# State space scan: one of four output products on GpSimd, and other numbers of buffers around it

## The chip, the cores and the metric

The kernel runs on one core of a Trainium2 chip. The time is the device time in microseconds (us) of one execution; lower is better. The core has five engines that run their own programs in order and wait for each other through semaphores: TensorE (PE: matmuls, into the banks of PSUM), VectorE (DVE), ScalarE (ACT), GpSimd (POOL) and SyncE (SP, which starts transfers). "PEld" in the profile is the loading of weights into TensorE.

## What is computed

The kernel is a network of eight layers on an x of 8 x 256 x 128. The change is in the seventh, a state space layer (batch and time together are 2048 columns, 128 channels stand on the partitions):

```python
x_dt = u @ W_xdt.T + b_xdt
dt = softplus(x_dt @ W_dt.T + b_dt)
Bt = u @ W_B.T + b_B            # 16 states
Ct = u @ W_C.T + b_C
# for each time step t, with A = -exp(A_log):
A_bar = exp(dt_t[:, :, None] * A)
h = A_bar * h + dt_t[:, :, None] * B_t[:, None, :] * u_t[:, :, None]
y_t = sum(h * C_t[:, None, :], axis=-1) + D * u_t
```

## The kernel before

The function `state_space` cuts the 2048 columns into 4 chunks (`NC`) of 512 (two sequences of 256 each), and each chunk into the 16 states (`NS`): 64 units, numbered g = 16 c + n. For one unit, all on tiles of 128 x 512 in f32:

- TensorE spreads the row B of state n over the 128 partitions (`spread_b`, into two banks in turn, `B_BANK`) and the row C (`spread_c`, two banks, `C_BANK`), each by one matmul with a matrix that picks the row.
- ScalarE copies the spread B from PSUM to SBUF (`b_in`, tile Bs, four places, `RING`) and makes the scan's factor exp(dt A) straight into PSUM (`factor`, two banks, `A_BANK`).
- GpSimd multiplies Bs with dt u (tile Bu, four places).
- VectorE runs the recurrence over time as one scan (tile h, two places), then the product of h with the spread C in PSUM (tile hc, four places).
- TensorE adds the hc of the 16 states up in a bank (`Y_BANK`), by a matmul with the identity, in f32: two passes, shown as two instructions. This matmul is called the total below.

The order on each engine is written out by hand. TensorE runs, in iteration g, the spread of B for g+3, the spread of C for g+2 (which waits for the hc of unit g, as that frees the bank), and the total of g:

```python
if g + 3 < UNITS:
    spread_b(g + 3)
if g + 2 < UNITS:
    spread_c(g + 2)
e.wait_ge(hc_ready, g + 1)
```

ScalarE runs `b_in(g + 1)` and then `factor(g)`; the factor of g waits for the scan of g-2, whose bank it takes. VectorE runs the scan of g (when factor and Bu are there) and the hc of g. Between them the work for the next chunk is laid: on TensorE after n = 3 (rows for dt, B and C) and n = 7, on ScalarE at n = 6 to 13 (six pieces), on VectorE at n = 9, 10 (two operations), 12 and 14 (dt, dt u and the skip), and at n = 2 the add of the finished chunk to x.

Of the kernel before, what the change touches and what calls it, by code (L numbers as in the profile page):

```python
# [9 lines left out]
ALU = mybir.AluOpType  # L10
# [7 lines left out]
CW = 512  # L18
# [1348 lines left out]
def state_space(nc, k):  # L1367
# [3 lines left out]
    with ctx:  # L1371
# [8 lines left out]
        one_of = sb("one_of", [6 * NS, 2 * NS])  # L1380
        pick = sb("pick", [6 * NS, 2 * NS, 128], BF16)
        Bs, Bu = sb("Bs", [128, RING, CW]), sb("Bu", [128, RING, CW])
        h, hc = sb("h", [128, 2, CW]), sb("hc", [128, RING, CW])
        set_up, picked, A_step, pick_ready, restart = sem("set_up"), sem("picked"), sem("A_step"), sem("pick_ready"), sem("restart")
        xdt_mm, xdt_ready, dt_mm, bc_mm, v_ready, neg_ready = sem("xdt_mm"), sem("xdt_ready"), sem("dt_mm"), sem("bc_mm"), sem("v_ready"), sem("neg_ready")
        ex_ready, log_ready, dt_ready, dtu_ready = sem("ex_ready"), sem("log_ready"), sem("dt_ready"), sem("dtu_ready")
        bc_ready, hi_ready, rest_ready, mid_ready, mid_moved, parts_ready = sem("bc_ready"), sem("hi_ready"), sem("rest_ready"), sem("mid_ready"), sem("mid_moved"), sem("parts_ready")
        b_mm, c_mm, bs_ready, ab_ready, bu_ready = sem("b_mm"), sem("c_mm"), sem("bs_ready"), sem("ab_ready"), sem("bu_ready")
        h_ready, hc_ready, y_mm, zd_ready, x_done = sem("h_ready"), sem("hc_ready"), sem("y_mm"), sem("zd_ready"), sem("x_done")
        B_BANK, C_BANK, A_BANK, Y_BANK = 0, 2, 4, 6  # L1390
        UNITS = NC * NS

        def wait(e, s, v):
            if v > 0:
                e.wait_ge(s, v)

        def after_first(a):

            return a.rearrange("p (b t) -> p b t", t=T)[:, :, 1:T]

        def rows_bank(c):

            return k.bank[A_BANK if c == 0 else Y_BANK + c % 2]

        def steps_bank(c):

            return k.bank[A_BANK + 1 if c == 0 else Y_BANK + c % 2]

        with nc.Block() as block:
            @block.gpsimd  # L1410
            def _(e):
                e.memset(one[:, :], 1.0).then_inc(set_up, 1)
                e.memset(one_of[:, :], 0.0).then_inc(picked, 1)
                for s in range(3):
                    e.wait_ge(picked, s + 1)
                    e.affine_select(out=one_of[:, :], in_=one_of[:, :], compare_op=ALU.not_equal, fill=1.0,
                                    base=-2 * NS * s, pattern=[[-1, 2 * NS]], channel_multiplier=1).then_inc(picked, 1)
                e.wait_ge(picked, 4)

                def lowest(c):  # L1420
                    e.wait_ge(mid_ready, c + 1)
                    wait(e, c_mm, (c - 1) * NS)
                    e.tensor_tensor(parts[LOWEST, c % 2, :], bc_rest[HIGH, :], bc_mid[HIGH, :], ALU.subtract).then_inc(parts_ready, 1)

                lowest(0)
                e.wait_ge(parts_ready, 1)
                for c in range(NC):
                    for n in range(NS):
                        g = c * NS + n
                        if n == 13 and c + 1 < NC:  # L1430
                            e.wait_ge(bu_ready, g)
                            lowest(c + 1)
                            e.wait_ge(parts_ready, c + 2)
                        e.wait_ge(bs_ready, g + 1)
                        e.wait_ge(dtu_ready, c + 1)
                        wait(e, h_ready, g - RING + 1)
                        e.tensor_tensor(Bu[:, g % RING, :], Bs[:, g % RING, :], dtu[:, c % 2, :], ALU.mult).then_inc(bu_ready, 1)  # L1437

            @block.tensor
            def _(e):  # L1440
                ln.pe(e)

                def rows_x(c):
# [12 lines left out]

                e.wait_ge(ln.z_ready, 1)
                rows_x(0)
                rows_bc(0)
                e.wait_ge(ln.z_ready, 2)  # L1460
                steps(0)
                e.wait_ge(pick_ready, 1)
                e.wait_ge(ln.z_ready, NC)

                def spread_b(g):

                    c, n = g // NS, g % NS
                    if n == 0:
                        e.wait_ge(parts_ready, c + 1)
                        e.wait_ge(mid_moved, c + 1)  # L1470
                    wait(e, bs_ready, g - 1)
                    e.matmul(k.bank[B_BANK + g % 2][:, :], pick[:, n, :], parts[:, c % 2, :], start=True, stop=True).then_inc(b_mm, 1)

                def spread_c(g):

                    c, n = g // NS, g % NS
                    wait(e, hc_ready, g - 1)
                    e.matmul(k.bank[C_BANK + g % 2][:, :], pick[:, n + NS, :], parts[:, c % 2, :], start=True, stop=True).then_inc(c_mm, 1)

                spread_b(0)  # L1480
                spread_c(0)
                spread_b(1)
                spread_c(1)
                spread_b(2)
                e.wait_ge(v_ready, 1)
                for g in range(UNITS):
                    c, n = g // NS, g % NS
                    if g + 3 < UNITS:
                        spread_b(g + 3)
                    if g + 2 < UNITS:  # L1490
                        spread_c(g + 2)
                    e.wait_ge(hc_ready, g + 1)
                    e.matmul(k.bank[Y_BANK + c % 2][:, :], k.ident[:, :], hc[:, g % RING, :], start=(n == 0),  # L1493
                             stop=(n == NS - 1)).then_inc(y_mm, 1)
                    if c + 1 < NC:
                        if n == 3:
                            rows_x(c + 1)
                            rows_bc(c + 1)
                        if n == 7:
                            steps(c + 1)  # L1500

            @block.scalar
            def _(e):
# [34 lines left out]
                def b_in(g):  # L1538
                    e.wait_ge(b_mm, g + 1)
                    wait(e, bu_ready, g - RING + 1)  # L1540
                    e.activation(Bs[:, g % RING, :], k.bank[B_BANK + g % 2][:, :], ACT.Copy).then_inc(bs_ready, 1)  # L1541

                def factor(g):
                    c, n = g // NS, g % NS
                    e.wait_ge(dt_ready, c + 1)
                    wait(e, h_ready, g - 1)
                    e.activation(after_first(k.bank[A_BANK + g % 2][:, :]), after_first(dt[:, c % 2, :]), ACT.Exp,  # L1547
                                 scale=k.A[:, n:n + 1]).then_inc(ab_ready, 1)

                x_in(0)  # L1550
# [5 lines left out]
                e.wait_ge(A_step, 2)  # L1556
                e.wait_ge(restart, 1)
                b_in(0)
                for g in range(UNITS):
                    c, n = g // NS, g % NS  # L1560
                    if c + 1 < NC:
                        if n == 6:
                            x_in(c + 1)
                        if n == 7:
                            bc_in(c + 1)
                        if n == 8:
                            high_in(c + 1)
                        if n == 11:
                            mid_in(c + 1)
                        if n == 12:  # L1570
                            exponential(c + 1)
                        if n == 13:
                            logarithm(c + 1)
                    if g + 1 < UNITS:
                        b_in(g + 1)
                    factor(g)

            @block.vector
            def _(e):
# [46 lines left out]
                steps_in(0)  # L1626
                e.wait_ge(v_ready, 1)
                e.wait_ge(xdt_ready, 1)
                e.memset(k.psum[:, A_BANK:A_BANK + 2, :].rearrange("p a (b t) -> p (a b) t", t=T)[:, :, 0:1], 0.0).then_inc(restart, 1)
                middle(0)  # L1630
                steps_out(0)
                e.wait_ge(restart, 1)
                for g in range(UNITS):
# [12 lines left out]
                    if n == 14:  # L1646
                        skip(c)
                    e.wait_ge(ab_ready, g + 1)
                    e.wait_ge(bu_ready, g + 1)
                    wait(e, hc_ready, g - 1)  # L1650
                    e.tensor_tensor_scan(h[:, g % 2, :], k.bank[A_BANK + g % 2][:, :], Bu[:, g % RING, :], 0.0,  # L1651
                                         ALU.mult, ALU.add).then_inc(h_ready, 1)
                    e.wait_ge(h_ready, g + 1)
                    e.wait_ge(c_mm, g + 1)
                    wait(e, y_mm, g - RING + 1)
                    e.tensor_tensor(hc[:, g % RING, :], k.bank[C_BANK + g % 2][:, :], h[:, g % 2, :], ALU.mult).then_inc(hc_ready, 1)  # L1656
                add(NC - 1)


# [627 lines left out]
```

## Time and profile before

| | us |
|---|---|
| median of three runs | 1260.41 (1257.14 to 1264.54) |
| the profiled execution | 1260.12 |
| its span, first to last instruction | 1258.3 |
| TensorE busy | 992.4 (79%) |
| VectorE busy | 980.7 (78%) |
| ScalarE busy | 730.2 (58%) |
| GpSimd busy | 287.8 (23%) |

The busy shares are of the whole program, whose stages have different limits; what the change touches runs from about 840 to 1000 us. The mean granted clock of TensorE over the span is 0.882 of its full 2.4 GHz. Stretches show as 1.00 (2.4 GHz), as 0.50 (1.2 GHz), or as a mean of the two.

### The profile page before, as it was taken

To read this page: it belongs to the slowest core of one execution; us is meant where nothing else is said; L and a number is where in the kernel's file an instruction comes from. 1 tells how busy PE (TensorE), PEld (TensorE's weight loads), DVE (VectorE), ACT (ScalarE), POOL (GpSimd) and SP (SyncE) were. 2 spreads that over 40 slices of the span, in tenths; PEclk is the share of its full clock that TensorE was granted. 3 is DMA by queue.
4 is the path that set the end of the run, shared out by engine and by line. 5 is a ranking of instruction groups with operands and counts; after the bars stand their busy time and mean duration, and the time that the engine had idled before them with its cause. 6 is when DMAs were issued, how large, how long until landed. Compare 5 with 4: busy or idle time off the path is not lost. (4 is left out here: it accounts for less than half of the span.)

```text
span 1258.3 us, 21794 instructions
## 1 busy us (share of the span) xinstructions
PE 992.4 (79%) x7001; PEld 600.9 (48%) x7001; DVE 980.7 (78%) x3588; ACT 730.2 (58%) x1175; POOL 287.8 (23%) x359
## 2 busy tenths in 40 slices
PE   7799984788888999644588889877777756898876
PEld 3357752133333777311366667632222224777665
DVE  3668895866633788695899999828999779999993
ACT  4477766044456777543466766656555555666763
POOL 1010005000001000034023232226555522223231
PEclk8999996579999999986789889898988966988989
DMA  8000003332200000000000000000000000000001
GB/s 212 1 1 1 1 0 83 95 52 45 35 2 1 1 1 0 1 0 0 1 2 2 2 2 2 1 1 1 1 0 1 1 1 1 2 2 2 2 2 35
DMA packets 29353, 18.71 MB, mean 15 GB/s; under 512 B 2859, under 2 KB 28220, under 8 KB 29244
## 3 DMA queue, kind: packets, MB, share of 16 engines
q1 hardware_dynamic: 26072, 14.74, 5.5%
q10 hardware_dynamic: 3172, 2.62, 0.7%
q8 instruction: 55, 0.90, 0.3%
q14 instruction: 54, 0.44, 0.1%
HBM read 12.96 MB, written 4.19 MB: 14 GB/s over the span
## 5 line engine op out<-in xcount | busy, mean ns | idle before, releaser
L1801 PEld LDWEIGHTS psum<-paired,onehot 128*64 128x64 f16 x2048 | 119.8, 208 | 31.1 <-DVE onehot L2178 16.6
L1801 PE MATMUL psum<-paired,onehot 128*64 128x64 f16 x2048 | 123.1, 288 | 11.8 <-ACT paired L1921 7.1
L992 ACT ACTIVATE P<-psum 128x1024 f32<-128x1024 f32 x64 | 65.5, 1024 | 100.9 <-PE psum L1039 100.9
L2035 POOL TENSOR_TENSOR WG<-WG,G 128x512 f32<-128x512 f32 x64 | 81.0, 1286 | 159.3 <-DVE share L2158 96.9
L1775 PE MATMUL psum<-zT,key_inT 128*64 128x128 f32 x1024 | 93.2, 352 | 18.6 <-ACT sims L1877 12.5
L670 ACT ACTIVATE h<-psum,smallT 128x512 f32<-128x512 f32 x128 | 84.6, 687 | 26.8 <-PE psum L135 26.4
L1144 DVE TENSOR_REDUCE m<-psum 128x2 f32<-128x512 f32 x128 | 81.2, 684 | 24.2 <-PE psum L1018 21.9
L782 DVE TENSOR_TENSOR hl<-h,hh 128x512 fp32r<-128x512 f32 x128 | 82.8, 689 | 22.0 <-ACT hh L678 19.0
L1775 PEld LDWEIGHTS psum<-zT,key_inT 128*64 128x64 f32 x1024 | 80.8, 183 | 37.4 <-ACT sims L1877 14.9
L1437 POOL TENSOR_TENSOR Bu<-Bs,dtu 128x512 f32<-128x512 f32 x64 | 82.0, 1286 | 59.1 <-ACT Bs L1541 49.6
L678 ACT ACTIVATE hh<-h 128x512 fp32r<-128x512 f32 x128 | 75.8, 627 | 30.6 <-DVE h L777 30.3
L1921 ACT ACTIVATE paired<-rows 64x1024 f32<-64x1024 f32 x64 | 67.6, 1056 | 39.9 <-DVE rows L2174 38.8
L2089 DVE FIND_INDEX8 topi<-tops,sims 128x8 uint32<-128x32 f32 x512 | 83.1, 184 | 0.0
L1651 DVE TENSOR_TENSOR_SCAN h<-psum,Bu 128x512 f32<-128x512 f32 x64 | 77.8, 1216 | 6.2 <-ACT psum L1547 4.1
L777 DVE TENSOR_TENSOR h<-psum,h 128x512 f32<-128x512 f32 x128 | 82.0, 682 | 0.6 <-PE psum L615 0.6
L1493 PE MATMUL psum<-hc,ident 128*128 128x512 f32 x128 | 75.8, 678 | 1.3 <-DVE hc L1656 1.3
L1018 PE MATMUL psum<-slots 48*128 48x256 bf16 x256 | 53.4, 323 | 27.6 <-DVE m L1144 19.0
L1054 PE MATMUL psum<-P,Vh 128*32 128x256 f32 x512 | 71.7, 403 | 3.9 <-ACT P L992 2.9
L2178 DVE TENSOR_TENSOR onehot<-low_no,lowT 128x4096 f16<-128x4096 f16 x32 | 71.9, 2284 | 0.0
L1811 PE MATMUL psum<-low_part_of,ident 128*128 128x256 f16 x128 | 46.6, 483 | 31.6 <-ACT low_part_of L1929 31.6
L135 PE MATMUL psum<-hh,w2h 128*128 128x512 f32 x128 | 61.8, 483 | 9.8 <-DVE hl L782 9.8
L117 DVE TENSOR_TENSOR zT<-psum,rstd 128x512 f32<-128x512 f32 x32 | 22.0, 687 | 57.3 <-ACT rstd L110 57.3
(298 smaller groups left out, 2265.4 us busy)
## 6 DMA issues: line engine op xcount, KB each, us to landing
slots<-attention_parts SPq DMA_DIRECT2D x32, 96.0 KB
attention_parts<-parts ACTq DMA_DIRECT2D x18, 128.0 KB, 4.0
slots<-attention_parts SPq DMA_DIRECT2D x32, 64.0 KB
xin<-in_L_attn_a_x_dram SPq DMA_DIRECT2D x4, 256.0 KB, 4.4
w<-in_L_ffn_w_dram SPq DMA_DIRECT2D x1, 1024.0 KB, 5.6
key_out<-in_L_ffn_key_out_dram SPq DMA_DIRECT2D x2, 512.0 KB
slots<-attention_parts SPq DMA_DIRECT2D x32, 32.0 KB
out_dram<-xout SPq DMA_DIRECT2D x4, 256.0 KB, 2.9
```

What stands on the lines that cost most here:

```text
L670: e.activation(h[:, x, s, :], k.bank[j % 4][:, :], ACT.Relu, bias=k.b1[:, j:j + 1]).then_inc(h_ready, 1)
L678: e.activation(hh[:, x % RING, s, :], h[:, x, s, :], ACT.Copy).then_inc(hh_ready, 1)
L777: e.tensor_tensor(h[:, x, s, :], k.bank[W0 + x % 2][:, :], h[:, x, s, :], ALU.mult).then_inc(hw_ready, 1)
L782: e.tensor_tensor(hl[:, x % RING, s, :], h[:, x, s, :], hh[:, x % RING, s, :], ALU.subtract).then_inc(hl_ready, 1)
L1144: e.tensor_reduce(m[:, g // 8, h:h + 2], k.bank[g % 2].rearrange("p (a t) -> p a t", a=2), AX.X, ALU.max)\
L1437: e.tensor_tensor(Bu[:, g % RING, :], Bs[:, g % RING, :], dtu[:, c % 2, :], ALU.mult).then_inc(bu_ready, 1)
L1493: e.matmul(k.bank[Y_BANK + c % 2][:, :], k.ident[:, :], hc[:, g % RING, :], start=(n == 0), stop=(n == NS - 1)).then_inc(y_mm, 1)
L1651: e.tensor_tensor_scan(h[:, g % 2, :], k.bank[A_BANK + g % 2][:, :], Bu[:, g % RING, :], 0.0, ALU.mult, ALU.add).then_inc(h_ready, 1)
L1775: mm = e.matmul(k.bank[A0 + t % 2][r * LOW:(r + 1) * LOW, j * 128:(j + 1) * 128], k.key_inT[:, (4 * t + j) * LOW:(4 * t + j + 1) * LOW], t ...
L1801: mm = e.matmul(k.psum[h * LOW:(h + 1) * LOW, O0 + 2 * q + i // 8, i % 8 * 4 * HI:(i % 8 + 1) * 4 * HI], onehot[:, a, :, n], paired[:, :, ...
L2035: e.tensor_tensor(WG[:, :, quarter], WG[:, :, quarter], G[:, p % 2, :, quarter], ALU.mult).then_inc(wg_ready, 1)
L2089: i = e.max_index(topi[:, w, t * PH + h, :], tops[:, w, t * PH + h, :], sims[:, t, g:g + NK])
```

## The change

Units with g % 4 == 1 are done another way: ScalarE copies their spread C from PSUM into SBUF (`c_in`, one place, Cs), and GpSimd makes their hc from that copy (`read_out`), behind its Bu of unit g+2. Their total is issued one iteration later, behind that of the next unit. The spread of C for g+2 then waits for ScalarE's copy where unit g is one of these. PSUM's banks are dealt out anew: one for B's spread, two for C's, three for the scan's factor (`FACTORS`). h has four places. ScalarE runs its copies of B two units ahead of the factor in place of one. The rows and steps of the first chunk go to the banks of the totals.

```diff
-        h, hc = sb("h", [128, 2, CW]), sb("hc", [128, RING, CW])
+        h, hc, Cs = sb("h", [128, RING, CW]), sb("hc", [128, RING, CW]), sb("Cs", [128, CW])
...
-        B_BANK, C_BANK, A_BANK, Y_BANK = 0, 2, 4, 6
+        B_BANK, C_BANK, A_BANK, Y_BANK = 0, 1, 3, 6
+        FACTORS = 3
...
+        def on_pool(g):
+            return g >= 0 and g % 4 == 1
+        def by_pool(g):
+            return (g + 3) // 4
+        def by_dve(g):
+            return g + 1 - by_pool(g)
...
+                def read_out(g):
+                    e.wait_ge(cs_ready, by_pool(g))
+                    e.wait_ge(h_ready, g + 1)
+                    if g >= RING:
+                        e.wait_ge(y_mm, g - RING + 2)
+                    e.tensor_tensor(hc[:, g % RING, :], Cs[:, :], h[:, g % RING, :], ALU.mult).then_inc(hc_pool_ready, 1)
...
                         e.tensor_tensor(Bu[:, g % RING, :], Bs[:, g % RING, :], dtu[:, c % 2, :], ALU.mult).then_inc(bu_ready, 1)
+                        if on_pool(g - 2):
+                            read_out(g - 2)
...
-                    wait(e, bs_ready, g - 1)
-                    e.matmul(k.bank[B_BANK + g % 2][:, :], pick[:, n, :], parts[:, c % 2, :], start=True, stop=True).then_inc(b_mm, 1)
+                    wait(e, bs_ready, g)
+                    e.matmul(k.bank[B_BANK][:, :], pick[:, n, :], parts[:, c % 2, :], start=True, stop=True).then_inc(b_mm, 1)
...
-                    wait(e, hc_ready, g - 1)
+                    if on_pool(g - 2):
+                        e.wait_ge(cs_ready, by_pool(g - 2))
+                    elif g >= 2:
+                        e.wait_ge(hc_ready, by_dve(g - 2))
...
-                    e.wait_ge(hc_ready, g + 1)
-                    e.matmul(k.bank[Y_BANK + c % 2][:, :], k.ident[:, :], hc[:, g % RING, :], start=(n == 0),
-                             stop=(n == NS - 1)).then_inc(y_mm, 1)
+                    if not on_pool(g):
+                        e.wait_ge(hc_ready, by_dve(g))
+                        total(g)
+                    if on_pool(g - 1):
+                        e.wait_ge(hc_pool_ready, by_pool(g - 1))
+                        total(g - 1)
...
+                def c_in(g):
+                    e.wait_ge(c_mm, g + 1)
+                    wait(e, hc_pool_ready, by_pool(g) - 1)
+                    e.activation(Cs[:, :], k.bank[C_BANK + g % 2][:, :], ACT.Copy).then_inc(cs_ready, 1)
...
-                    wait(e, h_ready, g - 1)
-                    e.activation(after_first(k.bank[A_BANK + g % 2][:, :]), after_first(dt[:, c % 2, :]), ACT.Exp,
+                    wait(e, h_ready, g - FACTORS + 1)
+                    e.activation(after_first(k.bank[A_BANK + g % FACTORS][:, :]), after_first(dt[:, c % 2, :]), ACT.Exp,
...
                 b_in(0)
+                b_in(1)
...
-                    if g + 1 < UNITS:
-                        b_in(g + 1)
+                    if g + 2 < UNITS:
+                        b_in(g + 2)
                     factor(g)
+                    if on_pool(g - 1):
+                        c_in(g - 1)
...
-                    wait(e, hc_ready, g - 1)
-                    e.tensor_tensor_scan(h[:, g % 2, :], k.bank[A_BANK + g % 2][:, :], Bu[:, g % RING, :], 0.0,
+                    if on_pool(g) and g >= RING:
+                        e.wait_ge(hc_pool_ready, by_pool(g - RING))
+                    elif g >= RING:
+                        e.wait_ge(hc_ready, by_dve(g - RING))
+                    e.tensor_tensor_scan(h[:, g % RING, :], k.bank[A_BANK + g % FACTORS][:, :], Bu[:, g % RING, :], 0.0,
                                          ALU.mult, ALU.add).then_inc(h_ready, 1)
...
+                    if not on_pool(g):
+                        e.wait_ge(h_ready, g + 1)
+                        e.wait_ge(c_mm, g + 1)
+                        wait(e, y_mm, g - RING + 1)
+                        e.tensor_tensor(hc[:, g % RING, :], k.bank[C_BANK + g % 2][:, :], h[:, g % RING, :], ALU.mult).then_inc(hc_ready, 1)
```

## Rows read from the trace of the kernel before

**Rows 1.** By stretch: us, busy PE, PEld, DVE, ACT, POOL, clock, transfers.

```profile
854.00:996.00 142.00, 108.66 (x265) 37.19 (x266) 134.82 (x150) 84.04 (x139) 82.99 (x65) 0.91 0.00 1
```

**Rows 2.** Waits of VectorE from 850 to 1000: us, times, longest.

```profile
DVE h L1651 <- ACT psum L1547: 4.1, 5, 1.1
```

**Rows 3.** Timeline 989 to 1000, full clock: start, length, engine, line.

```profile
989.52 1.02 PE L1493 MATMUL psum<-hc,ident 128*128 128x512 f32 x2
...
990.38 0.38 PE L1472 MATMUL psum<-parts,pick 96*128 96x512 bf16 x1
990.40 0.69 DVE L1656 TENSOR_TENSOR hc<-psum,h 128x512 f32<-128x512 f32 x1
990.80 0.60 ACT L1541 ACTIVATE Bs<-psum 128x512 f32<-128x512 f32 x1 [0.68 <-PE psum L1472]
991.01 1.21 DVE L1651 TENSOR_TENSOR_SCAN h<-psum,Bu 128x512 f32<-128x512 f32 x1
...
991.15 0.39 PE L1478 MATMUL psum<-parts,pick 96*128 96x512 bf16 x1 [0.39 <-DVE hc L1656]
...
991.29 0.68 ACT L1547 ACTIVATE psum<-dt,A 128x510 f32<-128x510 f32 x1
991.38 1.02 PE L1493 MATMUL psum<-hc,ident 128*128 128x512 f32 x2
991.47 1.27 POOL L1437 TENSOR_TENSOR Bu<-Bs,dtu 128x512 f32<-128x512 f32 x1 [0.58 <-ACT Bs L1541]
992.26 0.69 DVE L1656 TENSOR_TENSOR hc<-psum,h 128x512 f32<-128x512 f32 x1
...
999.42 0.69 DVE L1619 TENSOR_TENSOR xT<-psum,zT 128x512 f32<-128x512 f32 x1 [2.11 <-PE psum L1493]
```

**Rows 4.** Timeline 848.9 to 858, half clock.

```profile
848.98 1.16 ACT L1541 ACTIVATE Bs<-psum 128x512 f32<-128x512 f32 x2
...
853.24 0.69 DVE L1656 TENSOR_TENSOR hc<-psum,h 128x512 f32<-128x512 f32 x1
...
853.98 0.61 PE L1478 MATMUL psum<-parts,pick 96*128 96x512 bf16 x1 [3.12 <-DVE hc L1656]
...
854.38 1.92 PE L1493 MATMUL psum<-hc,ident 128*128 128x512 f32 x2
...
856.09 0.63 PE L1472 MATMUL psum<-parts,pick 96*128 96x512 bf16 x1
...
856.76 0.60 ACT L1541 ACTIVATE Bs<-psum 128x512 f32<-128x512 f32 x1 [2.78 <-PE psum L1472]
...
857.25 0.68 ACT L1547 ACTIVATE psum<-dt,A 128x510 f32<-128x510 f32 x1
...
857.97 1.22 DVE L1651 TENSOR_TENSOR_SCAN h<-psum,Bu 128x512 f32<-128x512 f32 x1 [0.34 <-ACT psum L1547]
```

**Rows 5.** Timeline 862.5 to 866, a late spread of B.

```profile
863.54 0.39 PE L1472 MATMUL psum<-parts,pick 96*128 96x512 bf16 x1
...
865.18 1.22 DVE L1651 TENSOR_TENSOR_SCAN h<-psum,Bu 128x512 f32<-128x512 f32 x1 [0.87 <-ACT psum L1547]
```

**Rows 6.** Timeline 873 to 887, VectorE, the long pieces per chunk.

```profile
873.76 0.74 DVE L1591 TENSOR_SCALAR v<-psum,smallT 128x512 f32<-128x512 f32 x1
...
876.15 1.21 DVE L1651 TENSOR_TENSOR_SCAN h<-psum,Bu 128x512 f32<-128x512 f32 x1
...
884.01 1.27 DVE L1606 SCALAR_TENSOR_TENSOR dt<-v,neg 128x512 f32<-128x512 f32 x1
...
886.58 1.21 DVE L1651 TENSOR_TENSOR_SCAN h<-psum,Bu 128x512 f32<-128x512 f32 x1
```

**Rows 7.** By stretch, three of other stages.

```profile
540.00:560.00 20.00, 10.55 (x16) 4.14 (x16) 19.32 (x21) 6.54 (x8) 6.22 (x6) 0.74 0.00 0
...
1020.00:1040.00 20.00, 11.64 (x72) 8.27 (x71) 18.17 (x167) 9.70 (x16) 2.83 (x8) 0.59 0.01 2
1040.00:1060.00 20.00, 13.14 (x138) 8.65 (x136) 19.54 (x138) 9.14 (x17) 5.34 (x10) 0.67 0.01 1
```

More of the change, by code:

```diff
@@ L1382, in state_space @@
         Bs, Bu = sb("Bs", [128, RING, CW]), sb("Bu", [128, RING, CW])
-        h, hc = sb("h", [128, 2, CW]), sb("hc", [128, RING, CW])
+        h, hc, Cs = sb("h", [128, RING, CW]), sb("hc", [128, RING, CW]), sb("Cs", [128, CW])
+        hc_pool_ready, cs_ready = sem("hc_pool_ready"), sem("cs_ready")
         set_up, picked, A_step, pick_ready, restart = sem("set_up"), sem("picked"), sem("A_step"), sem("pick_ready"), sem("restart")
@@ L1399, in after_first @@
             return a.rearrange("p (b t) -> p b t", t=T)[:, :, 1:T]
+        def on_pool(g):
[4 more added lines that the diff above has]
+            return g + 1 - by_pool(g)
         def rows_bank(c):
-            return k.bank[A_BANK if c == 0 else Y_BANK + c % 2]
+            return k.bank[Y_BANK + c % 2]
         def steps_bank(c):
-            return k.bank[A_BANK + 1 if c == 0 else Y_BANK + c % 2]
+            return k.bank[Y_BANK + (1 if c == 0 else c % 2)]
         with nc.Block() as block:
@@ L1470, in spread_b, with total @@
                         e.wait_ge(mid_moved, c + 1)
-                    wait(e, bs_ready, g - 1)
-                    e.matmul(k.bank[B_BANK + g % 2][:, :], pick[:, n, :], parts[:, c % 2, :], start=True, stop=True).then_inc(b_mm, 1)
+                    wait(e, bs_ready, g)
+                    e.matmul(k.bank[B_BANK][:, :], pick[:, n, :], parts[:, c % 2, :], start=True, stop=True).then_inc(b_mm, 1)
                 def spread_c(g):
                     c, n = g // NS, g % NS
-                    wait(e, hc_ready, g - 1)
+                    if on_pool(g - 2):
+                        e.wait_ge(cs_ready, by_pool(g - 2))
+                    elif g >= 2:
+                        e.wait_ge(hc_ready, by_dve(g - 2))
                     e.matmul(k.bank[C_BANK + g % 2][:, :], pick[:, n + NS, :], parts[:, c % 2, :], start=True, stop=True).then_inc(c_mm, 1)
+                def total(g):
+                    e.matmul(k.bank[Y_BANK + g // NS % 2][:, :], k.ident[:, :], hc[:, g % RING, :], start=(g % NS == 0),
+                             stop=(g % NS == NS - 1)).then_inc(y_mm, 1)
                 spread_b(0)
                 spread_c(0)
+                spread_c(1)
                 spread_b(1)
-                spread_c(1)
                 spread_b(2)
@@ L1540, in b_in @@
                     wait(e, bu_ready, g - RING + 1)
-                    e.activation(Bs[:, g % RING, :], k.bank[B_BANK + g % 2][:, :], ACT.Copy).then_inc(bs_ready, 1)
+                    e.activation(Bs[:, g % RING, :], k.bank[B_BANK][:, :], ACT.Copy).then_inc(bs_ready, 1)
+                def c_in(g):
+                    e.wait_ge(c_mm, g + 1)
+                    wait(e, hc_pool_ready, by_pool(g) - 1)
+                    e.activation(Cs[:, :], k.bank[C_BANK + g % 2][:, :], ACT.Copy).then_inc(cs_ready, 1)
                 def factor(g):
@@ L1628, in _ @@
                 e.wait_ge(xdt_ready, 1)
-                e.memset(k.psum[:, A_BANK:A_BANK + 2, :].rearrange("p a (b t) -> p (a b) t", t=T)[:, :, 0:1], 0.0).then_inc(restart, 1)
+                e.memset(k.psum[:, A_BANK:A_BANK + FACTORS, :].rearrange("p a (b t) -> p (a b) t", t=T)[:, :, 0:1], 0.0).then_inc(restart, 1)
                 middle(0)
@@ L1649, in _ @@
                     e.wait_ge(bu_ready, g + 1)
-                    wait(e, hc_ready, g - 1)
-                    e.tensor_tensor_scan(h[:, g % 2, :], k.bank[A_BANK + g % 2][:, :], Bu[:, g % RING, :], 0.0,
-                                         ALU.mult, ALU.add).then_inc(h_ready, 1)
[L1653 to L1656, printed above, removed]
+                    if on_pool(g) and g >= RING:
[3 more added lines that the diff above has]
+                    e.tensor_tensor_scan(h[:, g % RING, :], k.bank[A_BANK + g % FACTORS][:, :], Bu[:, g % RING, :], 0.0,
+                                         ALU.mult, ALU.add).then_inc(h_ready, 1)
+                    if not on_pool(g):
[3 more added lines that the diff above has]
+                        e.tensor_tensor(hc[:, g % RING, :], k.bank[C_BANK + g % 2][:, :], h[:, g % RING, :], ALU.mult).then_inc(hc_ready, 1)
                 add(NC - 1)
```

## The prediction

> **What bounds the kernel now.** I read first the table by stretch, then VectorE's waits, then the timeline at both clock levels. The changed stage runs its 64 units (4 chunks of 16 states) from about 852 to 1000 us. In the table [rows 1] the reader sees VectorE busy 134.82 of 142 us, TensorE 108.66, ScalarE 84.04 and POOL 82.99: the stage is VectorE's. Its waits say the same: before the scan it stood only 4.1 us, in 5 places, for ScalarE's factor [rows 2]. The timeline [rows 3] gives the beat: product hc at 990.40, scan at 991.01, hc at 992.26, so 0.61 + 1.25 = 1.86 us a unit, two instructions back to back.
>
> What matters for this change is the loop that runs beside that beat, through four engines. One lap at the full clock [rows 3], from the end of an hc (990.40 + 0.69 = 991.09): TensorE starts the waiting spread of C 0.06 later (991.15) and the total 0.23 after that (991.38); 0.86 after a total comes the spread of B (989.52 to 990.38); 0.42 later ScalarE copies B (990.80), 0.49 later it makes the factor (991.29), and 0.72 after the factor's start a waiting scan starts (857.25 to 857.97 [rows 4]). So from hc's end to a scan that needs it: 0.06 + 0.23 + 0.86 + 0.42 + 0.49 + 0.72 = 2.78 us. At the half clock [rows 4] TensorE's pieces are longer: 853.98, 854.38, 856.09, 856.76 are steps of 0.40, 1.71 and 0.67, and the lap is 0.06 + 0.40 + 1.71 + 0.67 + 0.49 + 0.72 = 4.05 us.
>
> Today this lap joins the hc of unit g-3 to the scan of unit g: the spread of B for g+1 is queued behind the total of g-3, and ScalarE runs the copy for g+1 and then the factor of g. Between those two ends lie the two units between, less the 0.08 by which a scan starts ahead of the end of the hc before it (991.01, 991.09): 2 x 1.86 - 0.08 = 3.64 us; 2.78 fits in, 4.05 does not. The rows bear this out: the hc of unit 0 ends at 853.93, and the scan of unit 3 starts 4.04 later with an idle time of 0.34 put to ScalarE's factor [rows 4]. At the full clock it shows where a spread of B is late: B at 863.54, the scan 1.64 later, after 0.87 of idle time put to the factor [rows 5]; 0.42 + 0.49 + 0.72 is 1.63.
>
> **The change, part by part.** VectorE loses 16 of 64 products. Where a product goes, 0.61 goes, 9.8 us in all if nothing else sets the beat. POOL gains 16 products of two tiles in SBUF, as Bu is: 1.27 each [rows 3], 20 us on an engine that is busy 83 of 142. In a group of four units POOL has 5 x 1.27 = 6.35 us, less than VectorE's 3 x 1.86 + 1.21 = 6.79, so it doesn't become the bound. ScalarE gains 16 copies of C, 0.60 each as the copy of B; also not its bound.
>
> The step that decides is a quiet one: ScalarE's copies of B now run one unit further ahead. In iteration g it does the copy of g+2, then the factor of g. The spread of B for g+2 is still issued in TensorE's iteration g-1, that is behind the total of g-2, which waits for the hc of g-2. So the same lap now joins the hc of g-2 to the scan of g. Three banks for the factor don't help: the factor is queued on ScalarE behind a copy that waits for TensorE. Between those ends lies one unit: 1.86 - 0.08 = 1.78 us of room, or, where that unit is one of POOL's, 1.21 - 0.08 = 1.13. The lap is 2.78. VectorE will stand.
>
> I walk one group, units 0 to 4, unit 1 being POOL's, time from the end of unit 0's hc, full clock. Scan 1 runs to 1.13 (it had started 0.08 early, 1.21 long). TensorE: C of 2 at 0.06, total 0 at 0.29, B of 4 at 1.15. ScalarE: copy of 4 at 1.57, factor 2 at 2.06. Scan 2 starts at 2.78, hc 2 at 4.03, which ends at 4.72. Unit 1's total isn't issued until here: C of 4 at 4.78, total 2 at 5.01, total 1 at 5.87, B of 6 only at 6.73; copy 7.15, factor 4 at 7.64, scan 4 at 8.36, hc 4 ends at 10.30. The two side branches are earlier: ScalarE's copy of C for unit 1 comes behind factor 2 (2.74 to 3.34), C of 3 at 3.40, B of 5 at 3.63, its copy 4.05, factor 3 at 4.54, scan 3 at 5.26, hc 3 ends at 7.20; POOL's product runs about 3.4 to 4.7 and the Bu of unit 4 behind it ends near 6.0, in time for 8.36. So a group takes 10.30 us, of which VectorE stands some 3.5 (10.30 - 6.79): 1.65 before scan 2, 0.62 before scan 3, 1.24 before scan 4. At the half clock the same walk gives scan 2 at 4.05, hc 2's end at 5.99, C 6.05, totals 6.45 and 8.16, B of 6 at 9.87, copy 10.54, factor 11.03, scan 4 at 11.75, hc 4's end at 13.69.
>
> Now the group takes (991.09 - 853.93) / 15 = 9.14 us, 137.16 for the 15 groups from unit 0 to unit 60, with all per-chunk work of VectorE and its stalls in it [rows 3, 4]. That per-chunk work mostly falls into the new idle times. Only the two long pieces, both ahead of a scan in the place of scan 2, stick out: 873.76 to 876.15 is 2.39 and 884.01 to 886.58 is 2.57 [rows 6], against 1.65 of idle time: 0.74 + 0.92, times 3 chunks, 5.0 us. At the half clock the gap there is 4.05 - 1.13 = 2.92 and hides both. TensorE's rows for the next chunk (behind total 3 and total 7) delay a B whose scan, that of unit 5, could start at 9.98 and has to end only when scan 6 can start, at 10.30 + 2.78 = 13.08: 1.89 us of slack, so nothing for them. ScalarE's per-chunk work falls into its idle times, nothing too; uncovered, by the length of a factor, 0.68, its 18 pieces would be 12 us, which goes to the upper end.
>
> Start: one bank for B makes the second and the third copy wait a turn each, 0.60 + 0.06 + 0.67 = 1.33: copies at 848.98, 850.31, 851.64, factor 0 at 852.13, scan 0 at 852.85 instead of 851.99 (853.24 less 1.25 [rows 4]): +0.86. The single bank costs nothing later, since each spread of B comes long after the copy before it. End: from unit 60's hc to the last add 8.33 us (991.09 to 999.42 [rows 3]); no copy of B stands ahead of the last factors, and unit 61's product is gone: -0.6. Four places for h only let POOL read late; no time.
>
> The clock is the unknown. Held full: 15 x 10.30 + 5.0 = 159.5, against 137.16, +22.3, and with the +0.26 of start and end +22.6 us. Held half: 15 x 13.69 = 205.4, +68.5. TensorE will be busy less: a unit takes 0.23 + 0.23 + 0.86 of its time, a group 5.3 us of 10.30, as against 5.3 of 9.14 now. The present loop has TensorE busy for 77% and a clock of 0.91 [rows 1]; stretches where it is busy 53, 58 and 66% show 0.74, 0.59 and 0.67 [rows 7], mean 0.67. I take halfway, 0.79: 58% of the time at the upper level. A group is then 1 / (0.58/10.30 + 0.42/13.69) = 11.50; 15 of them 172.4, what sticks out 0.58 x 5.0 = 2.9, so 175.3 - 137.16 + 0.26 = +38.4. At 0.91 (82% upper) it is 10.78 a group and +28.9; at 0.67 (34%) 12.31 and +49.5.
>
> The Trainium skill, TensorE: Matmul & The Clock Gate, Part 1, says that the throttled state is the default and that activity releases it. The rows agree in direction: less busy stretches show a lower clock [rows 7]. By it the case with the clock held full is the less likely one.
>
> The profiled execution took 1260.12 us with a span of 1258.30; the median of three was 1260.41. I sum on 1260.12: 1298.5, said as 1299.
>
> **Rivals.**
> (a) The clock stays at 0.91 or above in spite of the gaps: for it, the gaps are short (1.5 to 2 us); against it, they come in each group. 1283 to 1289 us.
> (b) The clock sinks to the lower level for most of the stage: 1310 to 1328. Against it: at the half clock TensorE works 10 of 13.69 us, and the table's busy stretches bring the clock back.
> (c) The other side: faster. The lap doesn't bind, because the spread of B for g+2 is ready before factor g needs it, and VectorE keeps its beat. Then 16 x 0.61 = 9.8 us go, 1250 us; with the 4.1 of stalls gone too, 1246. It decides at a lap of 1.78 us (1.13 around a unit of POOL's); I find 2.78, and [rows 4] show the lap at the half clock to 0.01. For it only VectorE's full share.
> (d) The lap binds, but in part: TensorE or ScalarE catch up after chunk borders, and half the groups keep a beat near the present one: +5 to +15, 1265 to 1275.
>
> **How the numbers follow.** My forecast, the lap of two units with a mixed clock (1289 to 1310): 0.60; (a) 0.18; (b) 0.12; (c) 0.05; (d) 0.05. Predicted 1299. The range 1280 to 1316 leaves out (c), (d) and most of (b). A difference under 0.5%, 6 us, can hardly be told from none here. Faster 0.05, same 0.02, slower 0.93.
>
> **What would show it.** Right: VectorE's idle time before the scan put to ScalarE's factor grows from 4.1 to some 50 us or more, mostly before units in the places of 2 and 4; scans of a group at 2.8, 5.3 and 8.4 after an hc's end at the full clock; two totals in a row just ahead of a late spread of B; the clock of the stage below 0.91. Wrong: scans back to back where a product went, VectorE still busy 95%, the stage ending near 990 us: then ScalarE's order costs nothing, and (c) holds. A last add near 1022 with a full clock would say (a); scans that wait for POOL's Bu would say that POOL's order binds, which I priced at nothing.

## The result, and the profile after

The changed kernel takes 1309.55 us (median of 4 runs, 1308.64 to 1313.67) against 1262.37 for the kernel before (four runs too): a ratio of 1.040 (95% interval 1.038 to 1.043). It is slower, by 47 us.

The table by stretch shows the loop of the changed kernel. Columns: us; busy time of TensorE, its weight loads, VectorE, ScalarE and POOL, with counts; granted clock; the last two are transfers.

```profile
854.00:1042.00 188.00, 129.50 (x259) 43.36 (x260) 121.82 (x132) 91.17 (x156) 99.70 (x80) 0.77 0.00 0
```

Beside [rows 1]: VectorE was busy 95% of its loop and is now busy 121.82 of 188 us, 65%; the clock is 0.77 in place of 0.91. Where VectorE's time goes is one row of the waits (total us, times, longest):

```profile
DVE h L1697 <- ACT psum L1587: 66.7, 41, 3.6
```

It stood 4.1 us for ScalarE's factor before [rows 2]; now 66.7. The ends of the loop, from the timeline of VectorE (start, length, engine, line):

```profile
853.31 1.22 DVE L1697 TENSOR_TENSOR_SCAN h<-psum,Bu 128x512 f32<-128x512 f32 x1 [3.00 <-ACT psum L1587]
854.56 0.69 DVE L1703 TENSOR_TENSOR hc<-psum,h 128x512 f32<-128x512 f32 x1
...
1041.10 0.69 DVE L1703 TENSOR_TENSOR hc<-psum,h 128x512 f32<-128x512 f32 x1
...
1050.12 0.69 DVE L1662 TENSOR_TENSOR xT<-psum,zT 128x512 f32<-128x512 f32 x1 [2.85 <-PE psum L1509]
```

From the end of unit 0's hc (854.56 + 0.69) to that of unit 60 (1041.10 + 0.69) it is 186.54 us, where it was 137.16 [rows 3, 4]: 49.4 more. This stretch, the 15 whole groups, is what I compare below; outside the stage the code of the program is the same. From the stage's first matmul to its last add it is 832.20 to 999.42 before and 833.09 to 1050.12 after, 49.8 us more, so nearly all of the loss lies in the loop.

One group of four units, from the timeline of the changed kernel. Unit 56's hc ends at 1029.36; L1505 is the spread of C, L1509 the total, L1496 the spread of B, L1576 ScalarE's copy of B, L1587 the factor, L1581 the copy of C:

```profile
1028.67 0.69 DVE L1703 TENSOR_TENSOR hc<-psum,h 128x512 f32<-128x512 f32 x1
...
1029.42 0.39 PE L1505 MATMUL psum<-parts,pick 96*128 96x512 bf16 x1 [1.96 <-DVE hc L1703]
...
1029.65 1.02 PE L1509 MATMUL psum<-hc,ident 128*128 128x512 f32 x2
...
1030.51 0.38 PE L1496 MATMUL psum<-parts,pick 96*128 96x512 bf16 x1
1030.93 0.60 ACT L1576 ACTIVATE Bs<-psum 128x512 f32<-128x512 f32 x1 [2.25 <-PE psum L1496]
1031.42 0.68 ACT L1587 ACTIVATE psum<-dt,A 128x510 f32<-128x510 f32 x1
1032.03 0.59 ACT L1581 ACTIVATE Cs<-psum 128x512 f32<-128x512 f32 x1
1032.14 1.22 DVE L1697 TENSOR_TENSOR_SCAN h<-psum,Bu 128x512 f32<-128x512 f32 x1 [1.64 <-ACT psum L1587]
...
1032.67 0.61 PE L1505 MATMUL psum<-parts,pick 96*128 96x512 bf16 x1 [1.78 <-ACT Cs L1581]
...
1033.39 0.69 DVE L1703 TENSOR_TENSOR hc<-psum,h 128x512 f32<-128x512 f32 x1
...
1034.14 0.61 PE L1505 MATMUL psum<-parts,pick 96*128 96x512 bf16 x1 [0.44 <-DVE hc L1703]
...
1034.55 3.62 PE L1509 MATMUL psum<-hc,ident 128*128 128x512 f32 x4
...
1036.21 0.69 DVE L1703 TENSOR_TENSOR hc<-psum,h 128x512 f32<-128x512 f32 x1
...
1037.96 0.63 PE L1496 MATMUL psum<-parts,pick 96*128 96x512 bf16 x1
...
1038.63 0.60 ACT L1576 ACTIVATE Bs<-psum 128x512 f32<-128x512 f32 x1 [3.71 <-PE psum L1496]
...
1039.12 0.68 ACT L1587 ACTIVATE psum<-dt,A 128x510 f32<-128x510 f32 x1
...
1039.84 1.22 DVE L1697 TENSOR_TENSOR_SCAN h<-psum,Bu 128x512 f32<-128x512 f32 x1 [2.94 <-ACT psum L1587]
...
1041.10 0.69 DVE L1703 TENSOR_TENSOR hc<-psum,h 128x512 f32<-128x512 f32 x1
```

The first half is the lap of the prediction at the full clock: hc's end 1029.36, C +0.06, total 1029.65, B 1030.51, copy 1030.93, factor 1031.42, scan 1032.14, which is 2.78 after the hc. TensorE then stands 1.78 us until ScalarE has copied C, and the spread of C at 1032.67 takes 0.61 us in place of 0.39: the clock has fallen. The two totals at 1034.55 run back to back, 3.62 us, the next spread of B comes at 1037.96, the scan at 1039.84, 5.76 after the hc's end at 1034.08 (3.64 were walked at the full clock, 5.76 at the half). The whole group takes 1041.79 - 1029.36 = 12.43 us.

### The profile page after: what moved, and what is told of

The parts are those of the page before. It is cut to its first block and busy times, and to the rows that moved or that the text cites. A ratio compares the mean times of both kernels' runs of the same rounds, so it can differ in the third digit from the quotient of the medians.

```text
span 1308.1 us, 21824 instructions
## 1 busy us (share of the span) xinstructions
PE 1011.7 (77%) x7001; PEld 610.0 (47%) x7001; DVE 969.3 (74%) x3572; ACT 738.5 (56%) x1191; POOL 307.2 (23%) x375
## 5 line engine op out<-in xcount | busy, mean ns | idle before, releaser
L1697 DVE TENSOR_TENSOR_SCAN h<-psum,Bu 128x512 f32<-128x512 f32 x64 | 78.2, 1221 | 67.2 <-ACT psum L1587 66.7
L1822 PE MATMUL psum<-zT,key_inT 128*64 128x128 f32 x1024 | 89.9, 345 | 18.2 <-ACT sims L1924 12.8
L1576 ACT ACTIVATE Bs<-psum 128x512 f32<-128x512 f32 x64 | 38.1, 596 | 98.6 <-PE psum L1496 98.1
L1509 PE MATMUL psum<-hc,ident 128*128 128x512 f32 x128 | 89.9, 821 | 2.2 <-DVE hc L1703 2.2
L1505 PE MATMUL psum<-parts,pick 96*128 96x512 bf16 x64 | 31.3, 492 | 59.1 <-DVE hc L1703 31.4
```

What stands on the lines that cost most here:

```text
L1509: e.matmul(k.bank[Y_BANK + g // NS % 2][:, :], k.ident[:, :], hc[:, g % RING, :], start=(g % NS == 0), stop=(g % NS == NS - 1)).then_inc(y ...
L1697: e.tensor_tensor_scan(h[:, g % RING, :], k.bank[A_BANK + g % FACTORS][:, :], Bu[:, g % RING, :], 0.0, ALU.mult, ALU.add).then_inc(h_ready, 1)
L1822: mm = e.matmul(k.bank[A0 + t % 2][r * LOW:(r + 1) * LOW, j * 128:(j + 1) * 128], k.key_inT[:, (4 * t + j) * LOW:(4 * t + j + 1) * LOW], t ...
```

## The experiments

Each kernel is measured against the kernel before on the same chip. "15 groups" is the stretch from the end of unit 0's hc to that of unit 60's, in us; "idle" is VectorE's time before a scan put to ScalarE's factor, in us; both come from one profiled execution. The row of the kernel before gives its medians in the four comparisons.

| kernel | median us | ratio to before (95%) | 15 groups | idle |
|---|---|---|---|---|
| before | 1259.2 to 1262.4 | 1 | 137.16 | 4.1 |
| the change | 1309.55 | 1.040 (1.038 to 1.043) | 186.54 | 66.7 |
| copies of B one ahead | 1271.05 | 1.009 (1.006 to 1.012) | 147.72 | 20.8 |
| before, copies two ahead alone | 1297.27 | 1.030 (1.027 to 1.032) | 169.32 | 39.1 |
| B ahead of the total | 1280.72 | 1.017 (1.014 to 1.020) | 156.96 | 31.4 |
| filling matmuls | 1291.10 | 1.024 (1.020 to 1.027) | 169.20 | 48.0 |
| copies one ahead, two banks for B | 1267.48 | 1.006 (1.003 to 1.009) | 145.30 | 20.0 |
| the same, late total | 1254.67 | 0.996 (0.994 to 0.999) | 137.85 | 13.9 |
| the change, late total alone | 1306.01 | 1.039 (1.035 to 1.043) | 186.16 | 64.9 |
| copies one ahead, late total, one bank | 1260.93 | 1.003 (1.000 to 1.005) | 137.16 | 12.9 |
| two banks, late total, rows split | 1256.13 | 0.998 (0.996 to 0.9995) | 133.94 | 12.8 |
| the same, filling matmuls | 1259.83 | 1.001 (0.999 to 1.003) | 138.47 | 14.7 |

**Copies of B one ahead.** The changed kernel with one thing undone:

```diff
                 b_in(0)
-                b_in(1)
...
-                    if g + 2 < UNITS:
-                        b_in(g + 2)
+                    if g + 1 < UNITS:
+                        b_in(g + 1)
                     factor(g)
```

> The changed kernel, in which ScalarE's copies of B run one unit ahead of the factor again, as before the change; the product on POOL, the copy of C, the one bank for B, the three for the factor and the four places for h all stay. Theory (the lap of two units is what costs): the lap now joins the hc of unit g-3 to the scan of unit g again, the group walks at about 6.9 us of VectorE's beat plus some 1.3 of work per chunk, so 1245 to 1262 us, and VectorE's idle time before the scan for ScalarE's factor falls from 66.7 to under 15 us. Rival (what was added costs: the copy of C on ScalarE, the wait of C's spread for it, POOL's product, or the single bank for B): still 1290 us or more, with the waits for the copy of C still there.

Measured 1271.05. The 15 groups shrink by 38.8 us, of the 49.4 that the change cost, and the idle time from 66.7 to 20.8. So undoing the order of ScalarE's queue takes away most of the loss, but the kernel stays 11 us above the one before, neither in the range of my theory nor in that of its rival. A second cause was left.

**Before, copies two ahead alone.** The same edit the other way round, on the kernel before:

```diff
                 b_in(0)
+                b_in(1)
...
-                    if g + 1 < UNITS:
-                        b_in(g + 1)
+                    if g + 2 < UNITS:
+                        b_in(g + 2)
```

> The kernel before, with one thing of the change alone: ScalarE's copies of B run two units ahead of the factor. Theory: the lap of two units binds here too, 4.72 us for two units at the full clock (2.36 a unit against VectorE's 1.86) and 5.99 at the half clock, less what VectorE's work per chunk fills: 1278 to 1305 us, with some 30 us or more of VectorE's idle time before the scan put to the factor. Rival (the product on POOL and what hangs on it costs): within 6 us of the kernel before.

Measured 1297.27, within the theory's range. This order alone, without any product on POOL, lengthens the 15 groups by 32 us.

**B ahead of the total.** The changed kernel, with the spread of B one unit earlier in TensorE's queue:

```diff
                 spread_b(2)
+                spread_b(3)
...
-                    if g + 3 < UNITS:
-                        spread_b(g + 3)
                     if g + 2 < UNITS:
                         spread_c(g + 2)
+                    if g + 4 < UNITS:
+                        spread_b(g + 4)
```

> The changed kernel, in which TensorE issues the spread of B one unit earlier, behind the spread of C and ahead of the total, so the total (0.86 us at the full clock, 1.71 at the half) drops out of the lap; ScalarE's copies stay two ahead. Theory: the lap shrinks from 2.78 to 1.92 us, for the second half of a group from 3.64 to 1.92, a group walks at 7.7 us plus work per chunk, 1250 to 1270 us. Rival (ScalarE's queue is the cause whatever TensorE does, as the copy still stands ahead of the factor, or the copy of C and POOL cost): 1290 us or more.

Measured 1280.72, above the range. The lap did shrink: where no work for the next chunk lies in a group, scans follow the hc of two units before by 1.91 and 1.92 us in its best halves (1.92 was expected). But those groups still took 8.11 and 8.99 us, and the ones with work for a chunk 9.0 to 11.8. It gives back 29.6 us of the 49.4; what the remaining 20 are stays open.

**Filling matmuls.** The changed kernel, with work for TensorE in the thin part of each group:

```diff
+                    if on_pool(g):
+                        for _ in range(5):
+                            e.matmul(k.bank[Y_BANK + c % 2][:, :], none[:, :], parts[:, c % 2, :], start=False, stop=False)
                     if g + 2 < UNITS:
                         spread_c(g + 2)
```

> The changed kernel with five more matmuls for each of POOL's units (weights of zero, added to the bank of the totals, so nothing changes in it), which TensorE runs behind the spread of B and ahead of the spread of C that waits for ScalarE's copy: 5 x 0.22 = 1.1 us at the full clock in a gap of some 2. Theory A (TensorE's clock falls after the thin first half of each group and so slows just the long run of two totals): the second half of a group takes 3.6 to 3.8 us from hc to scan where it took 5.0 to 5.8, the stage's granted clock rises from 0.77 to 0.9 or more, and the time falls to 1280 to 1292 us. Theory B (the clock's mean is no matter of these gaps, or more work on TensorE only delays the spreads): 1309 us or up to 15 more.

Measured 1291.10, in the range of theory A. The table by stretch of its loop, columns as above:

```profile
853.00:1026.00 173.00, 124.69 (x342) 43.09 (x342) 125.13 (x134) 92.23 (x158) 101.77 (x81) 0.93 0.00 0
```

The clock is 0.93 in place of 0.77, with 16 x 5 matmuls more. One of its groups, from its timeline (L1527 are the filling matmuls, L1507 to L1511 as L1505 to L1509 above, L1703 the scan, L1709 hc):

```profile
1002.34 0.69 DVE L1709 TENSOR_TENSOR hc<-psum,h 128x512 f32<-128x512 f32 x1
...
1004.39 1.24 PE L1527 MATMUL psum<-parts,none 96*128 96x512 bf16 x5
...
1005.80 1.22 DVE L1703 TENSOR_TENSOR_SCAN h<-psum,Bu 128x512 f32<-128x512 f32 x1 [1.64 <-ACT psum L1593]
...
1007.06 0.69 DVE L1709 TENSOR_TENSOR hc<-psum,h 128x512 f32<-128x512 f32 x1
...
1008.03 1.88 PE L1511 MATMUL psum<-hc,ident 128*128 128x512 f32 x4
...
1009.75 0.38 PE L1498 MATMUL psum<-parts,pick 96*128 96x512 bf16 x1
...
1011.38 1.22 DVE L1703 TENSOR_TENSOR_SCAN h<-psum,Bu 128x512 f32<-128x512 f32 x1 [1.24 <-ACT psum L1593]
...
1012.64 0.69 DVE L1709 TENSOR_TENSOR hc<-psum,h 128x512 f32<-128x512 f32 x1
```

hc's end 1003.03, scan 1005.80, 2.77 later; hc's end 1007.75, the two totals now 1.88 us in place of 3.62, B at 1009.75, scan at 1011.38, 3.63 later; the next hc ends at 1013.33. The group takes 10.30 us, as walked. Of the 15 second halves, from an hc to the scan two units on, 11 now take 3.62 to 3.77 us, where two did in the changed kernel. Six of the 15 groups take 10.3 to 10.6 us; in others TensorE still fell to the half clock. With more work for TensorE the 15 groups get 17.3 us shorter.

**Copies one ahead, two banks for B.** To find the other 11 us. Of the change only the product on POOL, the copy of C and the four places for h are left, with the order of the totals that goes with the product:

```diff
-        B_BANK, C_BANK, A_BANK, Y_BANK = 0, 1, 3, 6
-        FACTORS = 3
+        B_BANK, C_BANK, A_BANK, Y_BANK = 0, 2, 4, 6
+        FACTORS = 2
...
-                    wait(e, bs_ready, g)
-                    e.matmul(k.bank[B_BANK][:, :], pick[:, n, :], ...
+                    wait(e, bs_ready, g - 1)
+                    e.matmul(k.bank[B_BANK + g % 2][:, :], pick[:, n, :], ...
```

> The changed kernel with copies of B one ahead, two banks for B's spread and two for the factor, as before the change: what is left of the change is the product of every fourth unit on POOL, the copy of C, the four places for h. Theory (the single bank for B makes TensorE and ScalarE wait for each other, and this is the 11 us by which the version with copies one ahead and one bank stays above the kernel before): 1246 to 1262 us. Rival (the two totals in a row and the lower clock after them, or POOL's product colliding with VectorE's work, are those 11 us): 1266 us or more.

Measured 1267.48, in the range of the rival: the 15 groups take 145.30 us in place of 147.72. The single bank is at most a small part of the second cause.

**Late total.** On top of that, the total of POOL's unit moves behind the next spread of B:

```diff
                         spread_b(g + 3)
+                    if on_pool(g - 2):
+                        e.wait_ge(hc_pool_ready, by_pool(g - 2))
+                        total(g - 2)
                     if g + 2 < UNITS:
                         spread_c(g + 2)
...
-                    if on_pool(g - 1):
-                        e.wait_ge(hc_pool_ready, by_pool(g - 1))
-                        total(g - 1)
```

> As the one with two banks for B and copies one ahead, and the total of POOL's unit issued one step later, behind the next spread of B and ahead of the spread of C, where TensorE waits for the next hc. Theory (the second of two totals in a row delays the next spread of B by 0.86 to 1.71 us): 5 to 15 us below the one with two banks, 1238 to 1255 us, below the kernel before. Rival (that total isn't in any lap that binds once copies are one ahead): within 4 us of it.

Measured 1254.67, in the range, 12.8 us below the one before it and 4.6 below the kernel before. The 15 groups account for 7.5 us of the 12.8 (145.30 to 137.85); the rest isn't shown to be the move's: in the two profiles the stage already starts at different times, 834.50 and 827.87. What the move takes away can be seen in the version with copies one ahead and the totals still in a row (timeline; L1509 total, L1496 spread of B, L1587 factor, L1696 scan):

```profile
889.58 3.06 PE L1509 MATMUL psum<-hc,ident 128*128 128x512 f32 x4
...
892.48 0.38 PE L1496 MATMUL psum<-parts,pick 96*128 96x512 bf16 x1
...
893.39 0.68 ACT L1587 ACTIVATE psum<-dt,A 128x510 f32<-128x510 f32 x1
...
894.11 1.22 DVE L1696 TENSOR_TENSOR_SCAN h<-psum,Bu 128x512 f32<-128x512 f32 x1 [1.27 <-ACT psum L1587]
```

Two totals at 889.58 hold the spread of B back until 892.48; the scan behind it stands 1.27 us.

**Copies one ahead, late total, one bank.** Both moves, the bank for B left single.

> The changed kernel with copies of B one ahead and the late total of POOL's unit, one bank for B kept. Theory that the two totals in a row are the 11 us left: 1256 to 1264 us. Theory that the single bank for B is: 1266 to 1274 us, and the one with two banks without this move falls instead.

Measured 1260.93; the 15 groups take 137.16 us, the same as the kernel before. So undoing both moves, one after the other, gives back the 49.4: 38.8 us by ScalarE's order and then 147.72 - 137.16 = 10.6 by the totals. These shares hold for that sequence; in the next kernel the totals are moved with the order left as it is.

**The change, late total alone.**

> The changed kernel with one move alone: the total of POOL's unit is issued behind the next spread of B in place of ahead of it. Theory: the second half of a group, hc to scan, shrinks from 3.63 to 2.77 us at the full clock and from 5.76 to 4.05 at the half; by the 15 groups 13 to 26 us, so 1284 to 1297 us. Rival (the second total isn't in the lap): within 6 us of the changed kernel's 1309.

Measured 1306.01, and the 15 groups the same within 0.4 us: my expectation missed. The second halves did shrink (2.77 to 4.18 us in all 15, where 13 had taken 5.0 to 5.9), but the first halves of nine groups grew to 5.2 to 6.4. The other six groups got 12.4 us shorter together, these nine 12.1 longer. VectorE's timeline shows how, in the group of unit 44 (L1697 scan, L1649 and L1656 work for the next chunk):

```profile
990.88 0.69 DVE L1703 TENSOR_TENSOR hc<-psum,h 128x512 f32<-128x512 f32 x1
992.92 1.22 DVE L1697 TENSOR_TENSOR_SCAN h<-psum,Bu 128x512 f32<-128x512 f32 x1 [1.34 <-ACT psum L1587]
994.06 0.67 DVE L1649 SCALAR_TENSOR_TENSOR dt<-v,neg 128x512 f32<-128x512 f32 x1
...
995.37 1.75 DVE L1656 SCALAR_TENSOR_TENSOR zT<-zT,smallT,xT 128x512 f32<-128x512 f32 x1
997.04 1.21 DVE L1697 TENSOR_TENSOR_SCAN h<-psum,Bu 128x512 f32<-128x512 f32 x1
```

The total now stands ahead of the spread of B of the next group, so the scan of POOL's unit, at 992.92, is the late one; VectorE's work for the chunk, which used to lie in the idle time behind that scan, follows it undiminished. That holds for six of the nine; in the other three TensorE's rows for the next chunk now stand ahead of that late scan. With the copies two ahead, the move shifts which scan stands, and it gains only where no work for the next chunk lies behind it.

**Rows split, and filled.** The version with two banks and late total, TensorE's second row behind n = 5; then also nine filling matmuls at n = 10 and n = 14.

```diff
                         if n == 3:
                             rows_x(c + 1)
+                        if n == 5:
                             rows_bc(c + 1)
```

> The version with copies of B one ahead, two banks for B and the late total, in which TensorE's two rows for the next chunk (for dt behind n = 3, for B and C too) are split, the second behind n = 5. Theory: three of VectorE's longest waits for the factor left in that version (2.75, 2.17, 2.17 us) stand behind those two matmul pairs; split, each falls to about 1, so the time from the hc of unit 0 to that of unit 60 falls from 137.85 to 133 to 135 us and the kernel by 3 to 5. Rival (the rows find TensorE's idle time anyway, or the second piece only moves the wait): within 1.5 us.

> As the one with split rows, and nine matmuls with weights of zero, added to the bank of the totals, at n = 10 and n = 14, where TensorE waits while VectorE does the work for the next chunk. Theory (the half clock after those gaps costs VectorE waits for the factor): the granted clock of the stage rises to 0.95 or more and the loop falls by another 2 to 4 us. Rival (VectorE's own work fills those places, so the clock behind them costs nothing): within 1 us of the one with split rows, or slower.

Split: the 15 groups take 133.94 us, 3.9 less, in the range; the kernel takes 1256.13, so the fall of 3 to 5 us expected for it isn't shown (the intervals of the two ratios overlap). Filled: the clock of the loop is 0.97 in place of 0.90, but the 15 groups take 138.47 and the kernel 1259.83. The groups filled at n = 10 take 10.45 and 10.46 us, as without; those filled at n = 14 take 9.97, where they took 8.79 to 9.19. So the higher clock gave nothing at the first place, and at the second the filling cost more than it gave. That VectorE's own work is the bound at the first is an inference; no run takes that work away.

The lowest time is that of the version with copies one ahead, two banks and late total, at 0.996 of the kernel before (0.994 to 0.999). Its profile doesn't show the gain in the stage, though: from the stage's first matmul to its last add it takes 167.7 us, the kernel before 167.2, and it starts 4.3 us earlier. Only the split version has a shorter stage, 164.7, in one profiled execution. That the product on POOL itself gains is seen only in groups without work for a chunk, as the last one of the version at 0.996 (VectorE's timeline, hc of units 56 and 60):

```profile
978.91 0.69 DVE L1702 TENSOR_TENSOR hc<-psum,h 128x512 f32<-128x512 f32 x1
...
985.79 0.69 DVE L1702 TENSOR_TENSOR hc<-psum,h 128x512 f32<-128x512 f32 x1
```

985.79 - 978.91 = 6.88 us a group, where the kernel before needs 4 x 1.86 = 7.44 [rows 3]: 0.56 a product. At the chunk borders it is lost again; VectorE waits 13.9 us for the factor in place of 4.1.

## Why the prediction was right, and where it missed

The bound and the lap were right. VectorE was the bound, and the lap through four engines set the time once it joined units two apart: 2.78, 3.64 and 10.30 us were walked, 2.77, 3.63 and 10.30 appear in the kernel whose clock was held up. The cause named, ScalarE's copies running one unit further ahead, is shown by the two kernels that have that edit undone and that edit alone. For the second total ahead of the late spread of B, the other piece of the walk, the runs show 10.6 us once the copies run one ahead; with the copies two ahead, as walked, moving it gave 0.4. That three banks for the factor buy nothing, and that one bank for B costs nothing later, was seen only with copies one ahead, and for both at once: the 15 groups take 137.85 us (two banks each) and 137.16 (one and three) with the late total, 145.30 and 147.72 without it.

The time was in the range, but 11 us above the value forecast; against the kernel before, +47 in place of +38.4. The step that missed is the term for the clock: "58% of the time at the upper level", a group of 11.50 us, 172.4 for 15. The mean was well met (0.77 measured, 0.79 taken); what failed is to spread it evenly over a group. With 0.77 so spread a group would be 1 / (0.54/10.30 + 0.46/13.69) = 11.6 us, and it is 186.54 / 15 = 12.44. Of the 15 first halves, from an hc to the scan two units on, 12 ran at the full clock, 2.77 to 3.31 us; of the 15 second halves only two did, 3.77 us, and the others took 5.00 to 5.89. Against the walk at the full clock (15 x 10.30 = 154.5 us) the 15 groups are 32.0 longer, and 25.0 of that lie in the second halves. In most groups the clock went down in or behind the thin first half, where TensorE waits for the copy of C (1.78 us ahead of 1032.67 in the timeline above), and so just ahead of the run with two totals, the longest piece of the lap. The two groups whose second half kept the full clock are among the three that have TensorE's rows for the next chunk in their first half. The mean clock says how much of the time is slow, not which piece. The Trainium skill, TensorE: Matmul & The Clock Gate, Part 1, has activity as what releases the throttle. The filling matmuls agree: with them the clock is 0.93 in place of 0.77.

Smaller terms. What sticks out of the idle time was put at 2.9 us; at the full clock the first halves with VectorE's long pieces took 3.28 and 3.31 or 3.02 and 3.18 in place of 2.78, some 0.5 and 0.3 a chunk where 0.74 and 0.92 were counted, as pieces had become shorter (`neg` 0.69 us in place of 1.69, below). TensorE's rows for the next chunk, put at nothing, made first halves of 3.07 and 3.08, 0.3 each. The tail, put 0.6 shorter, stayed at 8.33 us (1041.79 to 1050.12). The start, put 0.86 longer, became 0.43 longer (first matmul to unit 0's hc, 21.04 and 21.47 us).

Rival (a), the clock holds (1283 to 1289), fell: the clock is 0.77, and with more work for TensorE, at 0.93, the kernel still took 1291. Rival (b) begins at 1310, next to the measured 1309.55, but its clock, at the lower level for most of the stage, is not what the table shows: 0.77 is the upper level for (0.77 - 0.50) / 0.50 = 54% of the time. Rival (c), the lap doesn't bind (1250), finds nothing for it in the traces; the product's gain that it counted on, 0.61 each, is real (0.56) but comes out only where nothing else is in the way. Rival (d), half the groups near the old beat, fell too: the shortest of the 15 takes 10.74 us, where the mean before was 9.14.

## What to carry to other kernels

When a queue written by hand runs a producer further ahead, follow each of its waits to the engine that must serve it: a consumer queued behind the early instruction inherits that wait, and a lap of 2.78 us that was hidden in two units of slack is the bound in one. Count the length of the lap against the units that it spans before counting what the busiest engine saves. And where TensorE lies in the lap, ask which of its pieces follows a thin stretch: here that piece was the one to price at the half clock.

## What was not expected of the hardware

VectorE's instructions with operands in SBUF alone changed length with what POOL did beside them. In the kernel before (first), after the change (second) and with copies one ahead (third), from the groups of lines (line, engine, operation, form, count; busy us, mean ns):

```profile
L1593 DVE SCALAR_TENSOR_TENSOR neg<-v 128x512 f32<-128x512 f32 x4 | 6.7, 1686 | 0.1
...
L1609 DVE TENSOR_TENSOR dtu<-dt,zT 128x512 f32<-128x512 f32 x4 | 2.8, 691 | 0.1
...
L1599 DVE COPY parts<-bc_mid 32x512 bf16<-32x512 bf16 x4 | 1.1, 283 | 0.1
```

```profile
L1642 DVE COPY parts<-bc_mid 32x512 bf16<-32x512 bf16 x4 | 4.4, 1102 | 0.1
...
L1636 DVE SCALAR_TENSOR_TENSOR neg<-v 128x512 f32<-128x512 f32 x4 | 2.8, 692 | 0.1
```

```profile
L1651 DVE TENSOR_TENSOR dtu<-dt,zT 128x512 f32<-128x512 f32 x4 | 5.6, 1402 | 0.1
L1635 DVE SCALAR_TENSOR_TENSOR neg<-v 128x512 f32<-128x512 f32 x3 | 5.4, 1800 | 0.1
```

The same `neg` takes 1686, 692 and 1800 ns, `dtu` 691 before and 1402 with copies one ahead, and the small copy 283 and 1102 (after the change). The scan and hc, with one operand in PSUM, kept 1.22 and 0.69 us in all three. With copies one ahead the long `neg` starts just behind a product of POOL's:

```profile
872.68 1.27 POOL L1445 TENSOR_TENSOR hc<-Cs,h 128x512 f32<-128x512 f32 x1
872.70 1.80 DVE L1635 SCALAR_TENSOR_TENSOR neg<-v 128x512 f32<-128x512 f32 x1
```

POOL's ends at 873.95 and `neg` 0.55 us later, at 874.50. In the changed kernel the `neg` at 881.98 starts with POOL idle and takes 0.69. So what POOL has running when such an instruction starts can lengthen it; in these three kernels the means above differ by 0.7 to 1.1 us, less than one operation of POOL's, 1.27 [rows 3]. The Trainium skill, SBUF — State Buffer, SBUF: two separate sides, says that VectorE and GpSimd share a pair of ports, and that the instruction that gets it first holds it to its end while the other waits. The trace agrees with that in these lines; no run here took one of the two away.

The second: the part of the program ahead of the changed stage, the same in all kernels, did not take the same time. The stage's first matmul in the version with two banks, and in the one with rows split:

```profile
834.50 1.96 PE L71 MATMUL psum<-xT,centre 128*128 128x512 f32 x4 [1.53 <-PEq L151]
```

```profile
827.03 1.95 PE L71 MATMUL psum<-xT,centre 128*128 128x512 f32 x4 [1.53 <-PEq L151]
```

7.5 us lie between them, more than the 4.6 by which the fastest version lies below the kernel before. Why the earlier stages differ stays open; a few tenths of a per cent of the whole kernel can't be put to the stage that was edited without looking at the stage itself.
